# Draining an attention pipeline in an order of its own: another bank, an earlier division, and products that nobody reads

## The edit

In the steps without a `head`, the key-value transposes of the group go to bank `H_A` at the end of the step that computed the matrix, and the mask reads them from there first in the next step. In the step without features but with a `tail` (n = 8), the numerators are multiplied first, brought back to rows before the routing's transposes and logits, and divided before the logits are read; ScalarE copies the numerators ahead of its normalisation, and in n = 7 it copies the transposed attention ahead of the last features. `keep_clock` issues products whose result is never read, in the steps without features and in waits of the first step.

```diff
 # ScalarE
-                if late:
-                    normalise("t", l_, ...)
+                if late and (feat or not tail):
+                    normalise_t()
...
+                if late and tail and not feat:      # after num_s and den_s
+                    normalise_t()
...
+                if feat and not head:               # ahead of unit(b, 3)
+                    out_of_psum("attt_psum", t_.n(), att_t[:, :], T_A[:, :], "attt")
                 if feat:
                     unit(b, 3)
-                if tail:
+                if tail and (head or not feat):
                     out_of_psum("attt_psum", t_.n(), att_t[:, :], T_A[:, :], "attt")
 # VectorE
+                if tail and not feat:               # ahead of the add of wo's product
+                    mask_kv(H_A)
...
-                if tail:
-                    dve.wait_ge(S["kv_psum"], t_.n())
-                    v.tensor_tensor(kvm..., T_B..., kv_mask..., ALU.mult).then_inc(S["kvm"], 1)
+                if tail and feat:
+                    mask_kv(T_B)
...
+                if tail and not feat:               # ahead of the logits' copy
+                    dve.wait_ge(S["numt_psum"], t_.n())
+                    ... the five instructions of the division, one after the other
                 if late:
                     dve.wait_ge(S["logit_psum"], l_.n())
...
-                if late and not tail:
+                if late and not feat:
                     for part in range(2, 8):
                         r = choose_next(part, r)
 # TensorE
+                if tail and not feat:
+                    num_and_den()                   # its second half waits for wo_used
+                    keep_clock(4)
                 if past >= 0:
-                    if tail and not feat:
-                        pe.wait_ge(S["kvt"], t_.n())
+                    rank_past()
+                if tail and feat:
+                    num_and_den()
+                if tail and not feat:
+                    back_to_rows()
                 if late:
+                    if not tail:
+                        pe.wait_ge(S["var_t"], l_.n())
+                        keep_clock(6)
                     pe.wait_ge(S["xf"], l_.n())
                     four_transposes(H_B, lambda t: row_buf[l_.off % 3][:, t, 0:C], S["xft_psum"])
+                    if not feat:
+                        keep_clock(3)
...
+                if head and not feat:
+                    pe.wait_ge(S["var_h"], h.n())
+                    keep_clock(6)
                 if head:
                     pe.wait_ge(S["ax"], h.n())
                     four_transposes(H_B, lambda t: ax[:, t, :], S["axt_psum"])
                 if head:
+                    if not feat:
+                        keep_clock(2)
                     pe.wait_ge(S["axt"], h.n())
                     unit(h, 0, not feat)
                 if tail:
                     pe.wait_ge(S["att"], t_.n())
                     four_transposes(T_A, lambda t: att[:, t, :], S["attt_psum"])
+                if feat and not head:
+                    pe.wait_ge(S["kvt"], b.n())
+                    four_transposes(H_A, lambda t: kvt[b.q][:, t, :], S["kv_psum"])
+                    pe.wait_ge(S["ang"], b.k(2, 4))
+                if tail and not head:
+                    keep_clock(3)
```

More of the change, by code:

```diff
@@ L720, in unit, with normalise_t @@
                         .then_inc(S["feat"], 1)
-                if late:
+                def normalise_t():
                     normalise("t", l_, lambda t: row_buf[l_.off % 3][:, t:t + 1, 0:C], "xf")
+                if late and (feat or not tail):
+                    normalise_t()
                 if feat:
@@ L1287, in choose_next, with mask_kv @@
                     return choose(part, logit[:, 0:GT, :], GT, row_buf[l_.off % 3], r) if late else None
+                def mask_kv(bank):
+                    dve.wait_ge(S["kv_psum"], t_.n())
+                    v.tensor_tensor(kvm[:, :, :, :].rearrange("p a j v -> p (a j) v"),
+                                    bank[:, :].rearrange("p (a v) -> p a v", v=HPC * DH),
+                                    kv_mask[:, :, :].rearrange("p a b -> p (a b)").unsqueeze(1)
+                                    .broadcast_to([P, 4 * NJ, HPC * DH]), ALU.mult).then_inc(S["kvm"], 1)
                 past = b.off - 3
                 r = None
+                if tail and not feat:
+                    mask_kv(H_A)
                 if late:
@@ L1342, in attention_step @@
                     finish_stats("h", h_tok)
+                if tail and not feat:
+                    dve.wait_ge(S["numt_psum"], t_.n())
+                    zz = T_B[:, :].rearrange("p (t h d) -> p t h d", t=GT, h=H)[:, :, :, 0]
+                    chain(v.tensor_tensor(zq[:, 0, :, :], zz, q_scale[t_.q][:, :, :], ALU.mult))
+                    chain(v.tensor_scalar(zq[:, 1, :, :], zq[:, 0, :, :], 1e-6, None, ALU.max))
+                    chain(v.reciprocal(zq[:, 2, :, :], zq[:, 1, :, :]))
+                    chain(v.tensor_tensor(zq[:, 0, :, :], zq[:, 2, :, :], q_scale[t_.q][:, :, :], ALU.mult))
+                    v.tensor_tensor(att.rearrange("p t (h d) -> p t h d", h=H),
+                                    T_A[:, :].rearrange("p (t h d) -> p t h d", t=GT, h=H),
+                                    zq[:, 0, :, :].unsqueeze(3).broadcast_to([P, GT, H, DH]), ALU.mult)\
+                        .then_inc(S["att"], 1)
                 if late:
@@ L1362, in attention_step @@
                     r = choose_next(3, r)
-                    if feat:
-                        less(3, tok)
+                    less(3, tok)
                     r = choose_next(4, r)
@@ L1368, in attention_step @@
                     r = choose_next(5, r)
-                    if feat:
-                        v.tensor_scalar(q_scale[b.q][:, :, :], scl[:, :, 0:H], 1.0 / M, None, ALU.mult)
+                    v.tensor_scalar(q_scale[b.q][:, :, :], scl[:, :, 0:H], 1.0 / M, None, ALU.mult)
                     step.after(t_tok)
@@ L1373, in attention_step @@
                     r = choose_next(6, r)
-                    if feat:
-                        absolute(b, 3)
+                    absolute(b, 3)
                     r = choose_next(7, r)
@@ L1627, in attention_step, with rank_past, num_and_den, back_to_rows @@
                     unit(b, 1, not tail)
-                if tail:
+                def rank_past():
+                    pe.wait_ge(S["picked"], past + 1)
+                    if feat:
+                        pe.wait_ge(S["qkv_used"], b.k(3, 4))
+                    rank(H_A[:, 0:GT * NE], GT, count[past % 2], S["rank_psum"])
+                def num_and_den():
+                    pe.wait_ge(S["kvm"], t_.n())
+                    pe.wait_ge(S["feat"], t_.k(3, 4))
+                    for a, dst in ((0, T_A), (1, T_B)):
+                        if a == 1 and not feat:
+                            pe.wait_ge(S["wo_used"], l_.n())
+                        for sc in range(2):
+                            for j in range(NJ):
+                                ins = mm(dst[j * VW:(j + 1) * VW, :], kvm[:, 2 * a + sc, j, :], qfeat[t_.q][:, sc, j, :],
+                                         start=(sc == 0), stop=(sc == 1), tile_position=(0, j * VW))
+                    ins.then_inc(S["num_psum"], 1)
+                def back_to_rows():
+                    pe.wait_ge(S["num"], t_.n())
+                    for t in range(GT):
+                        tr(T_A[:, t * P:(t + 1) * P], num_s[:, t, :], ident[:, :])
+                    four_transposes(T_B, lambda t: den_s[:, t, :], S["numt_psum"])
+                if tail and feat:
                     pe.wait_ge(S["kvt"], t_.n())
@@ L1634, in attention_step @@
                     unit(b, 2)
+                if tail and not feat:
+                    num_and_den()
+                    keep_clock(4)
                 if past >= 0:
-                    pe.wait_ge(S["picked"], past + 1)
-                    if tail and not feat:
-                        pe.wait_ge(S["kvt"], t_.n())
[L1639 to L1650, removed]
+                    rank_past()
+                if tail and feat:
+                    num_and_den()
+                if tail and not feat:
+                    back_to_rows()
                 if late:
+                    if not tail:
+                        pe.wait_ge(S["var_t"], l_.n())
+                        keep_clock(6)
                     pe.wait_ge(S["xf"], l_.n())
```

## The program it belongs to

```python
x = x + attn_a(layernorm(x))
x = x + ffn(layernorm(x))      # top 2 of 8 experts: route, gather, two products, scatter
x = x + attn_b(layernorm(x))   # the stage that is changed
x = x + ffn(layernorm(x))      # the same experts again, on new routes

def attn_b(x):                 # 16 heads of 8 values, m = 32
    phi = lambda x: concat([cos(x @ rf.T), sin(x @ rf.T)]) * exp(-|x|^2 / 2) / sqrt(m)
    KV = sum over n of phi(K)[n] * V[n];  K_sum = sum over n of phi(K)[n]
    return (phi(Q) @ KV / max(phi(Q) @ K_sum, 1e-6)) @ wo.T
```

## Baseline

| | |
|---|---|
| time, median of 3 runs | 716.25 us (714.25 to 717.8) |
| profiled execution: time, span | 718.17 us, 716.4 us |
| TensorE busy | 540.7 us (75%) |
| VectorE busy | 460.2 us (64%) |
| GpSimd busy | 381.0 us (53%) |
| ScalarE busy | 361.7 us (50%) |
| mean granted clock of TensorE | 0.898 |

### Profiler output for the unedited kernel

How to read it: one execution, slowest core, us unless ns; L and a number is a source line. 1 busy time by engine, 2 the same in 40 slices (tenths; PEclk the granted TensorE clock), 3 DMA queues, 4 the chain that set the end, 5 groups by cost and what they waited for, 6 DMA issues and landing times.

```text
span 716.4 us, 11265 instructions
## 1 busy us (share of the span) xinstructions
PE 540.7 (75%) x3688; PEld 398.6 (56%) x3698; DVE 460.2 (64%) x1679; ACT 361.7 (50%) x584; POOL 381.0 (53%) x483
## 2 busy tenths in 40 slices
PE   1768888874389999935789888988853289999940
PEld 1335444442179999924545564656523169999940
DVE  7879888855234545525799999999834425445415
ACT  2556666641045455414888788778722025546510
POOL 5214777777627777640122155456554627777650
PEclk9979999995689999976899999999975589999985
DMA  6993100011114334331001011000010113433319
GB/s 201 421 425 156 35 32 31 31 36 45 47 54 130 115 112 122 107 111 37 30 31 31 2 60 45 17 31 28 27 39 26 43 54 101 140 114 101 101 42 346
DMA packets 33632, 65.54 MB, mean 91 GB/s; under 512 B 7593, under 2 KB 17073, under 8 KB 31537
## 3 DMA queue, kind: packets, MB, share of 16 engines
q1 hardware_dynamic: 22672, 39.22, 15.4%
q0 software_dynamic: 10912, 25.74, 11.5%
HBM read 28.45 MB, written 36.49 MB: 91 GB/s over the span
## 4 chain that ended last, share of the span: by engine, by line
PE 46%; DVE 22%; POOL 12%; issue 9%; ACT 7%; DMA 3%; SPq 0%; POOLq 0%; DVEq 0%
PE TB L1455 18%; POOL xs_dram L489 7%; PE F L1446 4%; PE F L1448 4%; PE F L1447 4%; PE TA L1441 3%; DVE pair L1265 2%; PE TA L1678 2%; PE F L1621 2%; ACT sm L631 1%; PE TB L1711 1%; DVE x_all L1279 1%; PE TA L1648 1%; POOL rstd_a L507 1%; DVE x_all L1295 1%
## 5 line engine op out<-in xcount | busy, mean ns | idle before, releaser
L546 POOL DMA_INDIRECT y_dram<-pair,scatter_idx x128 | 125.2, 978 | 59.8 <-issue 38.7
L1455 PE MATMUL TB<-ew,hid 128*128 128x128 f32 x1024 | 119.6, 275 | 0.0
L1455 PEld LDWEIGHTS TB<-ew,hid 128*128 128x128 f32 x1024 | 117.0, 192 | 0.4 <-ACT hid L685 0.4
L685 ACT ACTIVATE hid<-F 128x1024 f32<-128x1024 f32 x64 | 65.7, 1027 | 89.3 <-PE F L1448 89.3
L818 DVE CAST xt_part<-TA 128x512 fp32r<-128x512 f32 x32 | 22.1, 692 | 106.3 <-PE TA L1441 106.3
L489 POOL DMA_INDIRECT xs_dram<-features,slot_idx x64 | 65.5, 1023 | 22.4 <-issue 22.4
L489 POOL DMA_INDIRECT xs_dram<-row_buf,slot_idx x64 | 63.7, 996 | 20.9 <-issue 20.9
L1446 PE MATMUL F<-xt_part,ew_part 128*128 128x512 f32 x128 | 55.0, 429 | 3.0 <-DVE xt_part L819 3.0
L1448 PE MATMUL F<-xt_part,ew_part 128*128 128x512 f32 x128 | 52.3, 408 | 0.0
L1447 PE MATMUL F<-xt_part,ew_part 128*128 128x512 f32 x128 | 51.7, 404 | 0.0
L1493 PE MATMUL F<-w1k,identb 128*128 128x512 bf16 x171 | 45.0, 402 | 0.8 <-issue 0.3
(11 more groups left out here) (314 smaller groups left out, 1279.6 us busy)
## 6 DMA issues: line engine op xcount, KB each, us to landing
xs_dram<-features SPq DMA_DIRECT2D x16, 1056.0 KB, 24.2
ew<-in_L_ffn_W SPq DMA_DIRECT2D x32, 256.0 KB, 3.1
y_in<-y_dram SPq DMA_DIRECT2D x16, 256.0 KB, 2.9
features<-y_dram SPq DMA_DIRECT2D x16, 256.0 KB, 5.5
x_all<-in_L_attn_a_x SPq DMA_DIRECT2D x8, 256.0 KB, 5.8
y_dram<-pair,scatter_idx POOLq DMA_INDIRECT x128, 2.2
out_dram<-x_all SPq DMA_DIRECT2D x8, 256.0 KB, 5.8
xs_dram<-features,slot_idx POOLq DMA_INDIRECT x64
```

Source lines behind the costliest of these rows:

```text
L546: g.indirect_dma_start(y_dram[:, :], bass.IndirectOffsetOnAxis(scatter_idx[s][:, t:t + 1], 0), expert_out[s][:, t, :], None).then_inc(scat ...
L685: a(hid[s][:, 2 * half:2 * half + 2, :], F[:, 2 * half:2 * half + 2, :], ACT.Gelu).then_inc(eh_ready, 1)
L1455: ins = mm(dst[:, t * P:(t + 1) * P], hidden(c, t), w(c), start=(t == 0 and c == 0 and not onto), stop=(t == GT - 1 and c == 3))
```

## A guess before measuring

It took the single-instruction chain from the last group's key-value matrix to GpSimd as the bound. The final add about 6 us earlier, plus about 1 us at the front, went with a forecast of 709.3 us, range 706 to 713.

## On the chip

New time over old: 0.9894, so faster.

The changed kernel took 708.5 us (median of 4 runs, 707.09 to 709.71) against 717.02 us for the kernel before (4 runs, 714.25 to 717.94): a ratio of 0.9894, 95% interval 0.9863 to 0.9926, or 8.5 us. The profiled execution took 707.91 us, with a span of 706.1 us. The ratios and their intervals in this document leave out two slow runs, one of the kernel before (1902.28 us) and one of the kernel with the first step's unread products alone (1426.39 us).

A forecast was written before the change was run, and what follows sets the result against it.

The forecast's parts named there:

- the last group's numerators start earlier: End of attention: key-value transposes no longer wait, attention is copied before the last features; numerators start near 522.1, 2.8 us earlier.
- they run at the high clock: Last group's numerators, 3.64 and 2.44 us against group 6's 1.92 and 1.72: earlier start may win up to 2.4 us.
- the logits, the output product and the choice: Behind the numerators: logits' delay shrinks 1.5 us, transposes and output product win about 1.3; group 6's choice costs about 3.6.
- GpSimd follows the final add: End of attention: group 6's first scatter and all behind it follow the last group's final add, near 535 instead of 541.07.
- the first step: Front: unread products start three microseconds before the first transposes, raising the clock under the 2.93 us projection: about 1 us.
- the experts' start: After the scatters: no separate gain claimed; everything behind group 6's first scatter was said to follow from its start.
- The opposite case that was named: Last group: clock stays low under numerators; unread products, 0.43 us each, push back logits and output product: about 715 us.

## Review

### Why the prediction was right in its total and wrong in three of its steps

The main cause is the new order of the drain. With that order alone, and none of the unread products, the kernel took 709.39 us against 715.71 us before on the same chip (ratio 0.991, interval 0.9868 to 0.9952): 6.3 us, with an interval of 3.4 to 9.4, beside the 8.5 of the whole change (708.5 against 717.02). From the add of group 5's output product to group 6's first scatter, two traces with the old order show 44.85 and 45.78 us, four with the new order 37.95 to 39.18. The forecast was 709.3 us in a range of 706 to 713, and 708.5 us was measured.

**Right: the last group's numerators start earlier.** They were put 2.8 us earlier. From the add of group 5's product they started after 23.95 us before (524.90 less 500.95) and after 21.11 us in the change (520.06 less 498.95): 2.84 us. ScalarE's last features end at 519.92 us there and the products follow at once.

**Right: they run at the high clock.** Up to 2.4 us was given. They took 6.08 us before, with a granted clock of 0.52 between 525 and 530 us, the lower level (1.2 GHz), and 3.64 us after (1.92 and 1.72), at 1.00, the higher one (2.4 GHz). The new order is enough: with it alone they took the same 1.92 and 1.72 us, with no unread product ahead of them. In the kernel before, TensorE had just waited 1.06 and 1.62 us for VectorE between small groups of instructions, and the clock from 520 to 525 us was 0.79; with the new order alone the last two waits were 0.34 and 0.85 us, and the clock there was 1.00 (first line before, second with the order alone):

```profile
520.00:525.00 5.00, 2.05 (x21) 1.78 (x25) 3.10 (x16) 0.22 (x1) 1.20 (x2) 0.79 0.04 14
...
520.00:525.00 5.00, 4.15 (x39) 1.66 (x37) 2.37 (x14) 1.44 (x2) 1.30 (x3) 1.00 0.04 14
```

The Trainium skill, in "TensorE: Matmul & The Clock Gate", under "What's actually happening", says that the engine is throttled by default and that activity releases it; these two stretches agree with that.

**Right: the logits, the output product and the choice.** From the end of the numerators' copy to the end of the return transposes it was 2.54 us before; after, 1.15 us (524.84 to 525.99). The attention's output product fell from 2.09 to 1.16 us. The whole choice of experts for group 6, put at 3.6 us on VectorE, ran from 528.86 to 532.27, that is 3.4, and the final add waited for it by 1.0 us, since the output product had ended at 531.16. Counted from the add of group 5's product, the final add came 6.9 us earlier (40.12 less 33.24), against 6 forecast: 2.84 us from the earlier start, 2.44 from the shorter numerators and 1.61 from what stands between them and the add (10.09 us before, 8.48 after). No run separates the parts of the new order from one another.

**Wrong: that GpSimd follows the final add.** The step was: "What counts is how much earlier the last group's final add, at 541.07, can start." It came 6.9 us earlier, but group 6's first scatter only 5.67. GpSimd was at group 5's eight scatters until 536.25 us, with the variance of the last group's rows, which it needs for normalising them, ready at 534.97; before, it had waited 7.75 us for that variance. The forecast took GpSimd as idle by then and never placed group 5's scatters in the new order, where the numerators and four unread products stand ahead of group 5's ranks (the products from which each row's slot in a bucket is made). Group 5's first scatter came 27.43 us after the add of group 5's product, and 25.37 us before the change. With the ranks put first it came after 25.35 us, GpSimd waited 0.83 us for the variance, and the way from group 5's add to group 6's scatter fell from 39.18 to 37.95 us: the missing 1.2 us.

**Wrong in size: the first step.** About 1 us was put for the higher clock under one projection. That projection did fall from 2.93 to 1.67 us, but the products behind it and group 0's key-value products (5.28 us before, 3.66 in the change) gain too where the clock stays up that long. From the first add of the experts' rows to group 0's first numerators the gain was 3.86 us in the change's trace. It is not firm: of four traces that have the same unread products there, two show 33.6 us and two 35.7 to 35.9, against 37.48 in the kernel before and 36.93 in the new order without them. Alone, these products were worth 1.4 us by the medians (714.34 us against 715.71) and 2.0 by the ratio (0.9972, interval 0.9952 to 0.9993, or 0.5 to 3.4 us).

**Not foreseen: the experts' start.** The forecast had all behind the scatters as a shift. In the profiled pair the first twelve expert products with their transposes took 6.30 us before and 3.47 after, with a granted clock of 0.56 from 580 to 585 us before and of 1.00 from 570 to 575 us after. This can't be credited to the drain's unread products. It took 3.46 us with the new order and no unread product at all, and 3.46 us in the old order with only the first step's; without the drain's products but with the first step's it took 4.78, and with all of them and the ranks first 4.91. The profiled spans are 10.3 us apart, and the medians 8.5; the span's difference holds these 2.83 us of the experts, the first step's 3.86 and the drain's 5.67, and against them the 1.86 us by which the experts' rows came later. What sets the clock there in a given execution stays open. The Trainium skill, in the same section of "TensorE: Matmul & The Clock Gate", says that the point at which the clock rises depends on a phase that does not start with the kernel, and that one kernel shows different counts of slow products from run to run; the two groups of first-step times above agree with that, but no run here isolates the phase.

**The opposite case that was named did not come.** It had the unread products pushing back the logits at the low clock. In step 8, where that last group's numerators are multiplied, they ran at the high clock and cost little: without all of those in the last steps the kernel took 708.01 us, and group 6's first scatter came 0.8 us sooner after group 5's add.

So the total came out close in part by luck, with errors that pulled in opposite directions: too much credited behind the final add, too little in the first step, none at the experts' start, and nothing set against it for rows that came 1.86 us later.

### What to carry to other kernels

At the end of this pipeline, the order that suited full overlap was a poor one: there the chain alone counted. So put its instructions ahead of whatever is only next in line, and let work that nobody waits for run behind it. When a chain is shortened, place the other engines' queues on the new times too, since the one that had slack (here eight scatters) may be the next to be waited for. Take unread products out again one place at a time: here those of the first step gained 1.4 to 2.0 us by themselves, and those of the drain nothing that could be measured.

### What the runs showed of the hardware that was not expected

Kernels that have the same instructions in a stretch can still have two times for it, by the clock that happens to be granted. The same 64 key-value products of group 0 took 3.66 us in the changed kernel and 5.67 us in the one that left out only the unread products of the last steps, with the same instructions ahead of them in both. The two had parted earlier: the four transposes ahead of the first projection took 0.66 and 1.11 us. The experts' first products took anything from 3.46 to 6.30 us across six traces. A single pair of profiles (10.3 us apart here, 8.5 in the medians) can credit a change with such luck unless the span is taken apart.
